# Criss-cross attention on eight cores: weight and first column tile loaded earlier, last row groups written out

## What was changed

Five things are done. (1) Wv is loaded at group 5 and split around group 10; column tile 0 is loaded at group 14 into the buffer that Wv has left (`xb`, no longer a slot of the ring) and split around group 18; its bias is added in place. (2) Column tile 1 is loaded at group 28, and tiles 2 and 3 behind the last store of row sums. (3) The last four iterations of the row pipeline are written out on every engine in another order: column tile 0's energies and exponentials stand ahead of the sums of the last row groups, and VectorE keeps part of the last group's own queries and keys. (4) The query and key biases and gamma come with `w_qk` as three more columns, and bv as a 128-row array; no DMA broadcasts a value. (5) The sums of the last three groups instead of two go straight to column tile 0's buffer. The host only lays out small arrays otherwise.

```diff
-WV_AT = NR - 7
-COLS_AT = NR - 6
-WV_SPLIT = NR - 4
-LATE = 2
+WV_AT = 5
+WV_SPLIT = 10
+FIRST_COLS_AT = 14
+FIRST_SPLIT = 18
+COLS_AT = NR - 4
+LATE = 3
 MASK = -(2.0 ** 127)
 SMALL = 6
+SMALLS = 3
...
         def x_col_slot(c):
-            return S_RING + c.n % C_RING
+            return S_RING + (c.n - 1) % C_RING
 
         def x_col(c, r):
+            if c.n == 0:
+                return xb[:, r, :]
             return tiles[:, x_col_slot(c), r * C:(r + 1) * C]
 
...
             def load_cols(c):
-                if c.n < C_RING:
+                if c.n <= C_RING:
                     tile_done(last_in_slot(x_col_slot(c)))
                 else:
 
                     sp.wait_ge(xb_ok, (c.n - C_RING + 1) * LINES)
-                sp.dma_start(tiles[:, x_col_slot(c), :], x_cols[c.n]).then_inc(xc_in[c.n % C_RING], 16)
+                sp.dma_start(tiles[:, x_col_slot(c), :], x_cols[c.n]).then_inc(xc_in[(c.n - 1) % C_RING], 16)
...
             def late_sums(g):
+
+                tile_done(last_in_slot(sums_slot(c0)))
                 for pair in range(PAIRS):
 
                     sp.wait_ge(zw_ok, g.n * PAIRS + pair + 1)
...
-            for g in range(NR):
+            for g in range(NR - LATE):
                 if row(g + AHEAD):
                     load_x(row(g + AHEAD))
                 if g == WV_AT:
                     sp.dma_start(xb[:, :, :].rearrange("p r n -> p (r n)"), w_v).then_inc(wv_in, 16)
-                    sp.dma_start(gam[:, :], gamma.to_broadcast([P, 1])).then_inc(b_in, 16)
-                    sp.dma_start(gbv[:, :], b_v.to_broadcast([P, C])).then_inc(b_in, 16)
-                if COLS_AT <= g < COLS_AT + C_RING:
-                    load_cols(group(NR + g - COLS_AT))
+                    sp.dma_start(gbv[:, :], b_v).then_inc(b_in, 16)
+                if g == FIRST_COLS_AT:
+
+                    sp.wait_ge(wv_split, CK)
+                    sp.dma_start(xb[:, :, :].rearrange("p r n -> p (r n)"), x_cols[0]).then_inc(first_in, 16)
+                if g == COLS_AT:
+                    load_cols(group(NR + 1))
                 if row(g + L_RING):
                     load_lines(row(g + L_RING))
-                if g == NR - LATE:
-                    load_early_sums(c0)
-                if g >= NR - LATE:
-                    late_sums(row(g))
                 store_sums(row(g))
-
+            late_sums(row(NR - 3))
+            load_early_sums(c0)
+            late_sums(row(NR - 2))
+            store_sums(row(NR - 3))
+            late_sums(row(NR - 1))
+            store_sums(row(NR - 2))
+            store_sums(row(NR - 1))
+            load_cols(group(NR + 2))
+            load_cols(group(NR + 3))
             tile_done(last_in_slot(sums_slot(group(NR + 1))))
             for slot in range(O_RING):
                 sp.wait_ge(sums_stored[slot], NR // O_RING * 32)
             load_sums(group(NR + 1))
             for u in range(NR, NR + NC):
-                c, after, ahead = group(u), group(u + S_RING), group(u + C_RING)
+                c, after, ahead = group(u), group(u + S_RING), group(u + C_RING + 1)
...
+            def own_kept(g):
+
+                pool.wait_ge(own_ok, (g + 1) * 4)
+
+            c0 = group(NR)
             for g in range(NR):
                 keep_own(row(g))
-
-            pool.wait_ge(own_ok, NR * 4)
-            for ck in range(CK):
-                wv_low(ck)
-            c0 = group(NR)
-            for r in range(LINES):
-                xc_low(c0, r)
-
-            pool.wait_ge(gbv_ok, 1)
-            pool.wait_ge(wv_split, CK)
+                if g == WV_SPLIT + 1:
+                    own_kept(g)
+                    wv_low(0)
+                    wv_low(1)
+                if g == WV_SPLIT + 2:
+                    own_kept(g)
+                    wv_low(2)
+                    wv_low(3)
+                if g == FIRST_SPLIT + 1:
+                    own_kept(g)
+                    xc_low(c0, 0)
+                    xc_low(c0, 1)
+                if g == FIRST_SPLIT + 2:
+                    own_kept(g)
+                    xc_low(c0, 2)
+                    xc_low(c0, 3)
+                if g == FIRST_SPLIT + 3:
+                    own_kept(g)
+                    pool.wait_ge(gbv_ok, 1)
+                    pool.wait_ge(xcl_ok, LINES)
+                    for r in range(LINES):
+                        add_bias(c0, r)
+
+            pool.wait_ge(own_ok, NR * 4 - 2)
             for u in range(NR, NR + NC):
                 for r in range(LINES):
-                    add_bias(group(u), r)
                     if group(u + 1):
                         xc_low(group(u + 1), r)
+                        add_bias(group(u + 1), r)
...
-            for g in range(-3, NR):
-                keep, weigh, turn = row(g + 2), group(g + 1), row(g + 3)
+            def keep_row_sums():
+
+                act.wait_ge(stat_mm, 1)
+                for half in range(2):
+                    rows = slice(half * (H // 2), (half + 1) * (H // 2))
+                    nc.scalar.activation(row_sum_t[rows, :], ps_t[1][0:H // 2, half * WH:(half + 1) * WH],
+                                         ACT.Copy).then_inc(stat_sum_ok, 1)
+
+            def turn_even(g):
+                for r in range(LOADED, LINES):
+                    if g.turned(r) % 2 == 0:
+                        keep_turned(g, r)
+
+            c0 = group(NR)
+            for g in range(-3, NR - 4):
+                keep, weigh, turn = row(g + 2), row(g + 1), row(g + 3)
                 if keep:
                     keep_lower(keep)
                 if weigh:
                     exps(weigh)
-                if g == NR - 1:
-                    row_factor(weigh)
-                if weigh:
                     pt_high(weigh)
-                for r in range(LOADED, LINES):
-                    if turn and turn.turned(r) % 2 == 0:
-                        keep_turned(turn, r)
+                turn_even(turn)
                 if WV_SPLIT <= g < WV_SPLIT + 2:
                     wv_high(2 * (g - WV_SPLIT))
                     wv_high(2 * (g - WV_SPLIT) + 1)
-                if WV_SPLIT + 1 <= g < WV_SPLIT + 3:
-                    xc_high(group(NR), 2 * (g - WV_SPLIT - 1))
-                    xc_high(group(NR), 2 * (g - WV_SPLIT - 1) + 1)
-            c0 = group(NR)
+                if FIRST_SPLIT <= g < FIRST_SPLIT + 2:
+                    xc_high(c0, 2 * (g - FIRST_SPLIT))
+                    xc_high(c0, 2 * (g - FIRST_SPLIT) + 1)
+            keep_lower(row(NR - 2))
+            exps(row(NR - 3))
+            pt_high(row(NR - 3))
+            exps(row(NR - 2))
+            keep_lower(row(NR - 1))
+            pt_high(row(NR - 2))
+            turn_even(row(NR - 1))
+            exps(row(NR - 1))
+            keep_row_sums()
+            pt_high(row(NR - 1))
+            exps(c0)
+            row_factor(c0)
+            pt_high(c0)
             zt_high(c0, 0)
...
+            def keep_row_tops():
+
+                dve.wait_ge(stat_mm, 1)
+                for half in range(2):
+                    rows = slice(half * (H // 2), (half + 1) * (H // 2))
+                    nc.vector.tensor_copy(row_top_t[rows, :],
+                                          ps_t[0][0:H // 2, half * WH:(half + 1) * WH]).then_inc(stat_top_ok, 1)
+
+            def turn_odd(g):
+                for r in range(LOADED, LINES):
+                    if g.turned(r) % 2 == 1:
+                        keep_turned(g, r)
+
+            c0 = group(NR)
+            for g in range(-3, NR - 4):
+                now, keep, weigh, turn = row(g), row(g + 2), row(g + 1), row(g + 3)
                 if weigh:
                     top_energy(weigh)
-                if g == NR - 1:
-
-                    dve.wait_ge(stat_ok, 4)
-                    joint_top(weigh)
-                    row_below(weigh)
                 if keep:
                     keep_upper(keep)
                 if now:
                     keep_sums(now, 0)
                     keep_sums(now, 1)
-                for r in range(LOADED, LINES):
-                    if turn and turn.turned(r) % 2 == 1:
-                        keep_turned(turn, r)
+                turn_odd(turn)
                 if g == WV_SPLIT:
                     scale_bias()
-                if g == NR - 1:
-                    pt_low(weigh)
-            c0 = group(NR)
+            top_energy(row(NR - 3))
+            keep_upper(row(NR - 2))
+            keep_sums(row(NR - 4), 0)
+            keep_sums(row(NR - 4), 1)
+            top_energy(row(NR - 2))
+            keep_upper(row(NR - 1))
+
+            dve.wait_ge(upper_kept, 3 * NR)
+            dve.wait_ge(lower_kept, 2 * NR)
+            for odd in range(2):
+                nc.vector.tensor_copy(own_lines()[half_rows(odd), NR * PAIRS - 1],
+                                      new_of(row(NR - 1))[half_rows(1), odd]).then_inc(last_own_ok, 1)
+            turn_odd(row(NR - 1))
+            top_energy(row(NR - 1))
+            keep_sums(row(NR - 3), 0)
```

(121 more changed lines are left out.)

## The program it belongs to

```python
# x: (4, 512, 128, 128) fp32; Wq, Wk: (64, 512); Wv: (512, 512); gamma: (1,)
q = einsum('oc,bchw->bohw', Wq, x) + bq
k = einsum('oc,bchw->bohw', Wk, x) + bk
v = einsum('oc,bchw->bohw', Wv, x) + bv
energy_H = einsum('bchw,bciw->bhwi', q, k)      # along a column
energy_H = where(diag, -inf, energy_H)
energy_W = einsum('bchw,bchj->bhwj', q, k)      # along a row
attn = softmax(concatenate([energy_H, energy_W], -1), -1)
out = einsum('bciw,bhwi->bchw', v, attn[..., :128])
out = out + einsum('bchj,bhwj->bchw', v, attn[..., 128:])
return gamma[0] * out + x
```

## Baseline

| what | value |
|---|---|
| median of three runs | 520.16 us |
| the profiled execution | 518.95 us, span 517.4 us |
| spans of the eight cores | 513.9 to 517.4 us |
| PE busy / DVE / ACT / POOL | 480.7 / 306.1 / 190.3 / 219.7 us |
| HBM read, written | 85.39 MB, 33.55 MB |

### One profiled run, no edit

One profiled execution on the slowest core, in us unless ns is written; L12 is line 12 of the kernel. 1 busy time (PEld: TensorE's weight loads), 2 busy tenths in 40 slices (PEclk: granted clock), 3 DMA queues, 4 the chain that ended last, 5 costly groups with the idle time before them and its releaser, 6 DMA issues.

```text
span 517.4 us, 10608 instructions; the slowest of 8 cores (513.9 to 517.4 us)
## 1 busy us (share of the span) xinstructions
PE 480.7 (93%) x3010; PEld 362.8 (70%) x3010; DVE 306.1 (59%) x613; ACT 190.3 (37%) x549; POOL 219.7 (42%) x268
## 2 busy tenths in 40 slices
PE   2999998999899989865999999999999999999997
PEld 1767666666666656523888888887888888888885
DVE  0355544554434555246767686767676777677773
ACT  0544333433323333251542344334442444244410
POOL 1222212222222222172645665575547554656570
PEclk9999999999989999886999999999999999999999
DMA  7999999999999999976444575447544764467222
GB/s 192 311 332 319 319 325 315 321 324 319 313 326 319 311 312 262 319 259 166 162 148 174 168 245 177 155 159 244 191 148 151 244 225 141 155 214 241 86 82 82
DMA packets 26766, 119.71 MB, mean 231 GB/s; under 512 B 3262, under 2 KB 3262, under 8 KB 16606
## 3 DMA queue, kind: packets, MB, share of 16 engines
q1 hardware_dynamic: 26710, 119.03, 70.9%
HBM read 85.39 MB, written 33.55 MB: 230 GB/s over the span
## 4 chain that ended last, share of the span: by engine, by line
PE 69%; DMA 26%; DVE 1%; issue 1%; ACT 1%; SPq 0%; DVEq 0%; ACTq 0%
DMA x_lines_in<-x_lines 25%; PE ps_y L900 11%; PE ps_y L902 11%; PE ps_y L901 11%; PE ps_z L848 7%; PE ps_t L890 6%; PE ps_y L789 5%; PE ps_z L875 3%; PE ps_z L873 3%; PE ps_z L874 3%; PE ps_p L834 2%; PE ps_y L782 2%; PE ps_t L856 2%; PE ps_e L813 2%; DMA tiles<-x_rows 2%
## 5 line engine op out<-in xcount | busy, mean ns | idle before, releaser
L414 POOL TENSOR_TENSOR x_lo<-tiles,x_hi 128x512 fp32r<-128x512 f32 x64 | 82.5, 1291 | 109.6 <-ACT x_hi L501 109.6
L408 POOL COPY qk_own<-qk_row 64x128 f32<-64x128 f32 x128 | 51.4, 402 | 170.6 <-DVE qk_row L577 157.8
L900 PE MATMUL ps_y<-wv_hi,t_hi 128*128 128x512 f32 x256 | 105.9, 414 | 0.2 <-DVE t_lo L659 0.2
L902 PE MATMUL ps_y<-wv_hi,t_lo 128*128 128x512 f32 x256 | 100.5, 392 | 0.0
L901 PE MATMUL ps_y<-wv_lo,t_hi 128*128 128x512 f32 x256 | 99.8, 390 | 0.0
L508 ACT ACTIVATE t_hi<-ps_t 128x512 fp32r<-128x512 f32 x64 | 38.0, 594 | 148.9 <-PE ps_t L890 148.8
L654 DVE COPY x_turned<-ps_t 128x512 f32<-128x512 f32 x32 | 22.1, 691 | 109.9 <-PE ps_t L856 109.9
L420 POOL TENSOR_TENSOR xb<-tiles,gbv 128x512 f32<-128x512 f32 x64 | 82.5, 1291 | 1.2 <-DVE ost L689 1.2
L689 DVE SCALAR_TENSOR_TENSOR ost<-ps_y,scale,xb 128x512 f32<-128x512 f32 x64 | 47.9, 749 | 45.5 <-PE ps_y L902 44.4
L789 PE MATMUL ps_y<-tiles,wqk 128*128 128x256 f32 x256 | 65.4, 399 | 0.0
L659 DVE TENSOR_TENSOR t_lo<-ps_t,t_hi 128x512 fp32r<-128x512 f32 x64 | 44.1, 689 | 26.7 <-ACT t_hi L508 26.7
(11 more groups left out here) (65 smaller groups left out, 686.6 us busy)
## 6 DMA issues: line engine op xcount, KB each, us to landing
tiles<-x_rows SPq DMA_DIRECT2D x31, 1024.0 KB, 17.8
x_lines_in<-x_lines SPq DMA_DIRECT2D x32, 512.0 KB, 17.5
row_sums<-ost SPq DMA_DIRECT2D x64, 256.0 KB, 14.7
tiles<-x_cols SPq DMA_DIRECT2D x16, 1024.0 KB, 8.7
tiles<-row_sums SPq DMA_DIRECT2D x15, 1024.0 KB, 6.7
out<-ost SPq DMA_DIRECT2D x15, 1024.0 KB, 4.8
tiles<-x_rows SPq DMA_DIRECT2D x4, 256.0 KB, 7.9
xb<-w_v SPq DMA_DIRECT2D x1, 1024.0 KB, 20.1
```

The costliest lines, as they stand in the source:

```text
L408: nc.gpsimd.tensor_copy(own[half_rows(odd), g.n * PAIRS + pair], new[half_rows(pair), odd]).then_inc(own_ok, 1)
L414: nc.gpsimd.tensor_tensor(x_lo[:, r, :], x_col(c, r), f32(x_hi[:, r, :]), ALU.subtract).then_inc(xcl_ok, 1)
L900: nc.tensor.matmul(bank, t_hi[:, r, l], wv_hi[:, ck, :], start=ck == 0, stop=False)
L902: last = nc.tensor.matmul(bank, t_lo[:, r, l], wv_hi[:, ck, :], start=False, stop=ck == CK - 1)
```

## On the chip

Run time went up by 4.4%.

The changed kernel takes 542.4 us (median of four runs, 541.79 to 543.52), the kernel before 519.57 us in the same comparison: ratio 1.0443, 95% interval 1.0425 to 1.046. It is 4.4% slower, 22.8 us, where 2.3% faster was forecast. Executions in which the cores of one die show a lower granted clock and take longer are left out of every ratio here.

A forecast was written before the change was run, and what follows sets the result against it. DMA was taken to bound the row stage, TensorE the column stage, with 21.5 us of dependent steps between. Cutting these to 12 to 13 us starts the first Wv projection near 235 instead of 247.68 us: 508 us, 503 to 514.

The forecast's parts named there:

- The early load of the other sums ... keeps it from being shorter: Between row and column stages: this load, waiting for the store of group 28, keeps the chain at 12 to 13 us.
- The column stage keeps its pace: Column stage: TensorE bounds it, busy 99.68 of 100 us, so the end moves with the first projection by Wv.
- It gives that back before the last groups: Row stage: loading 2 MB early delays the middle groups by about 6.6 us, returned before the last groups.
- The landing of the last row lines as the end of the row stage: Row stage end: last row lines, 20.41 us to land, arrive at about 226.2 us; after the change near 222 us.
- 12 to 13 us instead of 21.5: From the last row lines' landing to the first projection by Wv: the chain of short dependent steps shortens to this.
- The way to the other side: 2 MB starve TensorE mid row stage without return; copies and early sums queue behind stores: about 523 us; slower 0.03.
- The 1 us for the small transfers of the biases: Row stage: laying out the biases removes small transfers, worth perhaps 1 us.

## Review

### Why the prediction was wrong

The forecast was 508 us (503 to 514), by a first projection by Wv that comes 12 to 13 us earlier and a column stage that keeps its pace. Measured were 542.4 us against 519.57: that projection came 11.3 us later, and the stage behind it took 12.2 us longer.

**The main cause of the slowdown is in two side effects.** The first: making three groups direct instead of two cut the two loads of the other sums from 60 rows to 58, and a load of 58 rows ran on two of sixteen DMA engines, at 51 GB/s. The first join had to wait until these loads and the small copies issued behind them had landed, and no engine computed from 240 to 250 us. With these loads cut in 48 and 10 rows and nothing else changed, the first join came 6.7 us behind the last row sum instead of 20.5, and the kernel took 524.61 us in a single execution, 1.018 of the kernel before on that chip. With the loads of the old kernel cut in 58 and 2 rows, the old kernel became 15.8 us slower. The Trainium skill, "DMA: Bandwidth & Descriptors", section "Why a DMA increments its semaphore by 16 and not by 1", says that a DMA is shared by the largest number of engines up to 16 that divides the slowest dimension on both of its sides. By that rule 58 rows get 2 engines, 60 rows 15, 48 rows 16 and 10 rows 10. The 12.5% share of the queue agrees for 58. The semaphore that the first join waits for counted 66 increments with the 58 rows and 114 with 48 and 10, 48 more, as two times (16 + 10) engines are over two times 2.

The second: GpSimd was to subtract the low part of the next tile and then add its bias, instead of the bias first and for the current tile. That moved its 1.30 us subtraction over a small operation of VectorE, a minimum over 128x4 elements, which then took 1028 ns instead of 163, once in each tile. The exponentials came later by that, and TensorE waited about 0.5 us for them in each tile, 7.2 us in all. With GpSimd's old order alone put back, the minimum took 163 ns again, TensorE was busy 100% from 300 to 500 us, the period of a tile fell from 17.71 to 17.04 us, and the kernel took 1.0277 of the kernel before instead of 1.0443. In the old order GpSimd's subtraction lay over another small operation, a product of 128x4 elements that took 1258 ns and that no engine waited for. The Trainium skill, "SBUF — State Buffer", section "Who interferes with whom", says that a VectorE instruction with two SBUF inputs contends with a GpSimd instruction that reads SBUF, over shared ports that one of them holds exclusively, and that the order of issue decides who waits. The trace agrees: GpSimd began at 347.97 us and VectorE at 348.26, and they ended at 349.27 and 349.29 us. With both side effects undone the ratio was 1.0002 (0.9986 to 1.0018).

**"The early load of the other sums ... keeps it from being shorter"** was the step that failed first. The forecast counted this load as a wait for the store of one group and put its own transfer at nothing beyond the 12 to 13 us. From its issue at 230.32 us its transfer alone took some 20 us, and the small copies behind it held the join to 253.79 us.

**"The column stage keeps its pace"** failed as well. That TensorE bounds it was right, but it was read from a busy share of 99.68%, and how little slack the chain of small operations beside it had was not looked at, though the diff changed GpSimd's order there. A third, small part hid in the layout of the biases: three more columns of 4 bytes in the tile of the key and query weights made the matmuls behind it 396 instead of 389 ns long, and a column tile 17.04 instead of 16.90 us. With that tile widened to 64 more columns and the two other losses undone, the kernel took 513.51 against 516.14 us (0.9951, 0.9936 to 0.9966). This is the only net gain that the runs of a whole kernel show.

**"It gives that back before the last groups"** failed as well. The forecast set the cost of the 2 MB moved into the row stage to nothing. But the row tiles (`x_rows`), from which the queries and keys are projected, are issued seven groups ahead, so that before the change the last of them was issued at group 24, ahead of Wv (group 25) and the column tiles; these only delayed the row lines (`x_lines`). Loaded at groups 5 and 14, Wv and column tile 0 stand ahead of the last row tiles. With the two losses undone, the last projection ended at 217.3 us, 2.9 us later than in the old order on the same chip (214.39). With those 2 MB left out it ended 5.5 us earlier, near the 6.6 us that 2 MB at 316 GB/s had been put at.

**The landing of the last row lines as the end of the row stage** was the wrong path for the new kernel, and it was misread for the old one. The 20.41 us load that lands at 226.2 us is the last but one; the last was issued at 216.08 us and landed at 231.16 us on that core. By the median over the cores the last lines landed at 229.8 us before and 225.2 us after, so they did come 4.6 us earlier, about as much as the forecast had it. That gained nothing: the last row sum ended 2.9 us behind them before and 7.9 us after. It now ended 11.2 us behind the last projection, with the 2 MB (217.20 to 228.42) and without (211.72 to 222.96), so a chain of dependent steps that begins there bounds the end of the stage. The DMA engines did not: their share was 0.69 from 210 to 220 us and 0.56 from 220 to 230, while TensorE was busy 9.78 and 8.89 us of 10.

**"12 to 13 us instead of 21.5"** for what follows the row stage had the right sign and was counted from the wrong point. With the losses undone and the tile widened, it was 6.6 us from the last row sum to the first join, against 9.9 before, and 21.4 from the last projection of the row stage to the first by Wv (217.20 to 238.57), against 27.5 (218.53 to 246.06). So what was done to the end of the stage is worth 6.2 us, not the 12 to 13 us by which the projection by Wv was to come earlier. The early loads take about 3 of them, and the longer matmuls some 2; by these estimates little is left, which fits the ratio of 1.0002. How much of the 6.2 us is the new order and how much the granted clock, 0.83 from 210 to 230 us before and 1.00 after, was not separated; the kernel before is here the one that took 519.57 us, and the other ran on a chip where it took 516.14.

**The way to the other side** had been put at 523 us: a starved row stage without a later return, and copies and early sums queued behind the stores. Its first half came true: TensorE was busy 15.12 of 20 us from 70 to 90 us instead of 18.60, at a granted clock of 0.83 instead of 1.00, and 5.5 us had not come back at the last projection. The second half did not: the copies came late, but behind the early loads and not behind the stores. With only the rows of those loads cut otherwise and the same stores in the queue, the last small copy landed 2.61 us after its issue instead of 15.11. The 1 us for the small transfers of the biases was not separated by any run.

### What to carry to other kernels

When a change moves how many rows a transfer has, look at the number itself: 58 rows in place of 60 cost this kernel 13 us or more, and a cut in 48 and 10 took it back. Where a wait is for several transfers with one semaphore, the profile names the one that landed last, and that can be a small one held up behind another; the share of the DMA engines in that stretch says whether one crawls. Before loads are moved forward in a stage bound by DMA, list which later loads they now stand ahead of and what chain begins at those; and before a side engine is reordered beside a bound one, look at which small operations of its neighbour it will lie over.

### What the runs showed of the hardware that was not expected

- Two loads of 58 rows of 8 KB took 12.5% of the sixteen DMA engines and 51 GB/s, where the row stage had moved 318 GB/s from 160 to 200 us.
- Small copies of 8 KB issued behind those loads landed up to 15.11 us after their issue; behind loads of 48 and 10 rows it was 2.61 us.
- A VectorE operation on two tiny SBUF inputs took as long as the GpSimd operation beside it went on, 1028 instead of 163 ns, in 14 tiles out of 14. In the old order another such operation took 1258 ns, at no cost, as nothing waited for it.
- Tiles that start 12 bytes further on made fp32r matmuls over 512 columns take 396 instead of 389 ns at a granted clock of 1.00; one matmul followed the one before after 233 instead of 230 ns on average. Which operand does it stays open: the column sums, whose operands are allocated ahead of the widened tile, went from 389 to 395 ns as well.
